# Self- and cross-attention block: q, k and v as three float32r products of split operands, the MLP's second layer in two halves, three halves of query stacks

## What was changed

- q, k and v of both attentions (not q of the cross-attention) are computed as three float32r products, hi·hi + lo·hi + hi·lo. The weights are split once at the start; ScalarE writes the high part of the transposed input from PSUM and VectorE the low part (`t1`, `tc`).
- The gain of the first layer norm is multiplied into the weights, and its bias folded into the biases of q, k and v by small products at the start.
- The second layer of the MLP is two products: `ma` over the first four chunks of `inner`, added to the residual by VectorE, and `m` over the last four, added too. `inner` has four places instead of eight. `of`, `oq` and the like are gone.
- The query stacks are a ring of three halves instead of four. The probabilities keep their eight places, where the raw weights lie at the start.
- The table of beats is new throughout.

```diff
-        inner = sb("inner", [P, FC, T])
+        inner = sb("inner", [P, FC // 2, T])
...
+            def split_by_feature(dst, w_hi, w_lo, at, src_hi, src_lo, low_ready, count):
+
+                some = slice(at, at + P)
+                for c in range(HC):
+                    pe.matmul(dst, w_hi[:, c, some], src_hi[:, c, :], start=(c == 0), stop=False)
+                for c in range(HC):
+                    pe.matmul(dst, w_lo[:, c, some], src_hi[:, c, :], start=False, stop=False)
+                pe.wait_ge(low_ready, count)
+                for c in range(HC):
+                    last = pe.matmul(dst, w_hi[:, c, some], src_lo[:, c, :], start=False, stop=(c == HC - 1))
+                return last
+
+            def split_by_token(dst, src_hi, src_lo, w_hi, w_lo, at, t, low_ready, count):
+
+                some, to = slice(t * P, (t + 1) * P), slice(at, at + H)
+                for c in range(HC):
+                    pe.matmul(dst, src_hi[:, c, some], w_hi[:, c, to], start=(c == 0), stop=False)
+                    pe.matmul(dst, src_hi[:, c, some], w_lo[:, c, to], start=False, stop=False)
+                pe.wait_ge(low_ready, count)
+                for c in range(HC):
+                    last = pe.matmul(dst, src_lo[:, c, some], w_hi[:, c, to], start=False, stop=(c == HC - 1))
+                return last
...
-                        last = by_feature(d, qkv_w, (name == "k1") * H + part * P, feat_a, halves)
+                        last = split_by_feature(d, qkv_hi, qkv_lo, (name == "k1") * H + part * P, feat_a_hi, feat_a_lo,
+                                                low_turned["t1"], (b + 1) * HC)
...
+                    elif name == "ma":
+                        pe.wait_ge(gelu_ready, b * PAIRS + PAIRS // 2)
+                        last = by_token(d[:, 0:H], inner, mlp_w, 0, part, FC // 2)
                     else:
                         pe.wait_ge(gelu_ready, (b + 1) * PAIRS)
-                        last = by_token(d[:, 0:H], inner, mlp_w, 0, part, range(FC // 2, FC), FC)
+                        last = by_token(d[:, 0:H], inner_at(blike, FC // 2, FC // 2), mlp_w[:, FC // 2:FC, :], 0, part, FC // 2)
...
+                    elif name in low_turned:
+                        n = b * HC + part + 1
+                        dve.wait_ge(turned[name], n)
+                        nc.vector.tensor_tensor(feat_a_lo[:, part, :], d, feat_a_hi[:, part, :].bitcast(F32), ALU.subtract
+                                                ).then_inc(low_turned[name], 1)
...
-                        wait(sp, scores_made, (n - 1) * BEATS - (BEATS // 2 if part == 0 else 0))
+                        wait(sp, scores_made, (2 * n + part + 1 - (QRING if name[0] == "q" else 4)) * (BEATS // 2))
```

More of the change, by code:

```diff
@@ L29 @@
 BF16 = mybir.dt.bfloat16
+F32R = mybir.dt.float32r
 ACT = mybir.ActivationFunctionType
@@ L114 @@
[L114 to L119, removed]
@@ L148, in planned @@
             off += OFFSET[name]
-            if name in ("ma", "m") and part == "3" and slot == "X":
-                off -= 1
             if 0 <= like + off < NB:
@@ L214, in items, with q_turn @@
                         yield name, part, blike, b, None, None
+def q_turn(n, half):
+    return (2 * n + half) % QRING
 def is_dense(name):
-    return name[0] != "o" and name not in ("M", "S", "PV", "R1", "R2", "R3", "L1", "u", "G", "y", "ma", "dR",
-                                           "dq1", "dk1", "dq2", "dk2", "dC", "dF", "dP")
+    return name not in ("M", "S", "PV", "R1", "R2", "R3", "L1", "u", "G", "y", "dR", "dq1", "dk1", "dq2", "dk2", "dC", "dF", "dP")
 STARTED, BEFORE, _count = {}, {}, {}
@@ L331, in block_kernel, with inner_at @@
         probs = sb("probs", [P, 2 * GH, WMAX])
+        raw = probs[:].rearrange("p h w -> p (h w)")
+        qkv_raw = raw[:, 0:HC * 3 * H].rearrange("p (c n) -> p c n", c=HC)
+        kv2_raw = raw[:, HC * 3 * H:HC * 5 * H].rearrange("p (c n) -> p c n", c=HC)
+        key_bias = raw[0:1, HC * 5 * H:HC * 5 * H + T]
+        key_rest = raw[0:1, HC * 5 * H + T:HC * 5 * H + 3 * T].rearrange("p (c t) -> p c t", t=T)
+        inner_last = raw[:, 0:FC // 2 * T].rearrange("p (c t) -> p c t", t=T)
+        def inner_at(blike, first, n=1):
+            of = inner_last if blike == NB - 1 and first >= FC // 2 else inner
+            return of[:, first % (FC // 2):first % (FC // 2) + n, :]
         o_turn = sb("o_turn", [P, T])
@@ L349, in block_kernel @@
         late_loaded = sem("late_loaded")
+        bias_folded = sem("bias_folded")
+        bias_added = sem("bias_added")
+        qkv_hi_made = sem("qkv_hi_made")
+        qkv_lo_made = sem("qkv_lo_made")
+        kv2_split = sem("kv2_split")
         const_rows_loaded = [sem(f"const_rows_loaded_{turn_}") for turn_ in range(2)]
@@ L371, in block_kernel @@
         turned = {n: sem(f"{n}_turned") for n in ("t1", "tc", "tx", "t2", "ta1", "ta2")}
+        low_turned = {n: sem(f"{n}_low_turned") for n in ("t1", "tc")}
         hi = {n: sem(f"{n}_hi") for n in stack_loaded}
@@ L416, in released @@
                 return attn_ready, at.n * NG + g + 1
+            if name in low_turned:
+                return low_turned[name], b * HC + part + 1
             if name in turned:
@@ L426, in released @@
                 return square_ready, b * FC + part + 1
+            if name == "ma":
+                return half_added, b * TB + part + 1
             return out_ready, b * TB + part + 1
@@ L451, in load @@
                 for dst, src in weights:
-                    sp.dma_start(dst[:], src.rearrange("(c p) n -> p c n", p=P)).then_inc(loaded, 16)
-            load(weights_loaded, (proj1_w, w_proj1), (kv2_w, w_kv2), (q2_w, w_q2))
+                    sp.dma_start(dst, src.rearrange("(c p) n -> p c n", p=P)).then_inc(loaded, 16)
+            load(weights_loaded, (proj1_w[:], w_proj1), (kv2_raw, w_kv2), (q2_w[:], w_q2))
             def constant_rows(turn_):
                 for half in range(2):
[L459 to L463, removed]
+                    queries, keys = q_stack[q_turn(turn_, half)], k_stack[turn_][half]
+                    rows_ = [(keys[STACK:KMAX, :, :], no_bias), (keys[KMAX:KALL, :, :], signs["minus"][0:2, :]),
+                             (keys[KALL:KSTEP, :, :], step_k[:, LAST["cross"]:LAST["cross"] + T])]
+                    if 2 * turn_ + half < QRING:
+                        rows_ += [(queries[STACK:KMAX, :, :], signs["plus"][:]), (queries[KALL:KSTEP, :, :], step_q)]
+                    for dst, src in rows_:
                         sp.dma_start(dst, src.unsqueeze(1).to_broadcast([src.shape[0], NH // 2, T])
@@ L547, in _, with ln1_b, fold_v_bias @@
             pe.wait_ge(ident_made, IDENT)
+            pe.wait_ge(col_loaded, 16)
             pe.wait_ge(qkv_loaded, 16)
+            def ln1_b(c):
+                return col[:, COLS["ln1_b"][0] + c:COLS["ln1_b"][0] + c + 1]
+            for part in range(2 * HC):
+                for c in range(HC):
+                    last = pe.matmul(pv_out[:, part:part + 1], qkv_raw[:, c, part * P:(part + 1) * P], ln1_b(c),
+                                     start=(c == 0), stop=(c == HC - 1))
+            last.then_inc(bias_folded, 1)
+            def fold_v_bias():
+                pe.wait_ge(bias_added, 1)
+                for c in range(HC):
+                    last = pe.matmul(pv_out[:, H:2 * H], ln1_b(c).to_broadcast([P, P]), qkv_raw[:, c, 2 * H:3 * H],
+                                     start=(c == 0), stop=(c == HC - 1))
+                last.then_inc(bias_folded, 1)
             def turn(dst, src, part, ready=None, before=0):
@@ L599, in body @@
                         half, head = head // (NH // 2), head % (NH // 2)
-                        queries, keys = q_stack[at.n % 2][half], k_stack[at.n % 2][half]
+                        queries, keys = q_stack[q_turn(at.n, half)], k_stack[at.n % 2][half]
                         W = widths(at.kind)
@@ L648, in body @@
                             last.then_inc(pv_done, 1)
[L649 to L657 removed]
+                    if not is_dense(name):
                         continue
[L659 to L660 removed]
+                    bank = claim()
+                    recent.append(item)
+                    k += 1
                     d = dense[:, bank, :]
[L662 to L671 removed]
                     if name == "MT":
@@ L689, in body @@
                     elif name in ("q1", "k1"):
+                        if name == "q1" and part == 0 and blike == 0:
+                            pe.wait_ge(qkv_hi_made, 2)
+                            pe.wait_ge(qkv_lo_made, 2)
                         pe.wait_ge(turned["t1"], (b + 1) * HC)
-                        last = by_feature(d, qkv_w, (name == "k1") * H + part * P, feat_a, halves)
+                        last = split_by_feature(d, qkv_hi, qkv_lo, (name == "k1") * H + part * P, feat_a_hi, feat_a_lo,
+                                                low_turned["t1"], (b + 1) * HC)
                     elif name == "q2":
```

(83 more changed lines are left out.)

156 lines of the change are left out of this document (71 added, 85 removed).

## The computation

```python
x = layer_norm(hidden, ln1_g, ln1_b)
q, k, v = split(x @ c_attn_w + c_attn_b)                    # 256 -> 768
a = softmax(q k^T / 4, causal) v
hidden = hidden + merge_heads(a) @ attn_proj_w + attn_proj_b
x = layer_norm(hidden, lnx_g, lnx_b)
q = x @ q_attn_w + q_attn_b
k, v = split(encoder_hidden @ x_kv_w + x_kv_b)              # 256 -> 512
a = softmax(q k^T / 4 + scorer_logits, key <= query + 2) v
hidden = hidden + merge_heads(a) @ x_proj_w + x_proj_b
x = layer_norm(hidden, ln2_g, ln2_b)
out = hidden + gelu(x @ fc_w + fc_b) @ mlp_proj_w + mlp_proj_b   # 256 -> 1024 -> 256
```

## Baseline

| what | value |
|---|---|
| time, median of 3 | 1122.12 us (1120.16 to 1122.63) |
| the profiled execution | 1120.36 us, span 1118.6 us |
| TensorE matmul busy | 1033.0 us, 92% |
| VectorE / ScalarE / GpSimd busy | 774.7 / 607.1 / 446.2 us |
| 300 to 600 us of the span: TensorE / VectorE / ScalarE busy | 296.46 / 231.07 / 177.18 us, granted clock 1.00 |
| 0 to 60 us: TensorE busy | 32.83 us, granted clock 0.83 |

### One profiled run, no edit

One profiled execution on the slowest core, in us unless ns is written; L12 is line 12 of the kernel. 1 busy time (PEld: TensorE's weight loads), 2 busy tenths in 40 slices (PEclk: granted clock), 3 DMA queues, 4 the chain that ended last, 5 costly groups with the idle time before them and its releaser, 6 DMA issues.

```text
span 1118.6 us, 20170 instructions
## 1 busy us (share of the span) xinstructions
PE 1033.0 (92%) x7104; PEld 628.3 (56%) x7104; DVE 774.7 (69%) x1898; ACT 607.1 (54%) x1154; POOL 446.2 (40%) x818
## 2 busy tenths in 40 slices
PE   5469898999999999999999999999999999898977
PEld 2234545565476646675476646675476645564545
DVE  3377757787886778767886778767886777565413
ACT  2036545565754576545755567545755575456523
POOL 5224354446442454535443454435443343324120
PEclk9689998999999999999999999999999999999989
DMA  5984656443734544424724543424724411500000
GB/s 172 122 127 72 152 85 99 77 57 54 103 62 59 82 58 79 72 47 55 105 55 67 82 58 75 68 50 60 106 49 72 64 38 54 73 11 2 15 5 19
DMA packets 58007, 77.28 MB, mean 69 GB/s; under 512 B 11813, under 2 KB 32373, under 8 KB 57846
## 3 DMA queue, kind: packets, MB, share of 16 engines
q1 hardware_dynamic: 57908, 76.00, 42.0%
HBM read 17.45 MB, written 4.19 MB: 19 GB/s over the span
## 4 chain that ended last, share of the span: by engine, by line
PE 70%; DVE 9%; ACT 8%; DMA 4%; issue 4%; SPq 2%; POOL 2%; DVEq 0%; ACTq 0%; POOLq 0%
PE dense L567 18%; PE dense L561 17%; PE pv_out L643 11%; PE scores L629 10%; PE max_scores L609 6%; DVE row_max L860 4%; PE max_scores L612 4%; PE dense L555 3%; ACT probs L749 2%; DMA q_stack<-parts_q 2%; DMA q_stack<-max_rows 2%; SPq L526 2%; ACT inner L775 1%; PE dense L678 1%; DVE rest_k L893 1%
## 5 line engine op out<-in xcount | busy, mean ns | idle before, releaser
L749 ACT ACTIVATE probs<-scores 128x512 f32<-128x512 f32 (+3 forms) x768 | 383.7, 532 | 274.1 <-PE scores L629 270.3
L860 DVE TENSOR_REDUCE row_max<-max_scores 128x1 f32<-128x512 f32 (+6 forms) x1024 | 444.7, 482 | 106.3 <-PE max_scores L612 105.3
L1028 POOL TENSOR_SCALAR_AFFINE_SELECT probs<-probs 128x256 f32<-128x256 f32 x512 | 216.7, 444 | 404.2 <-ACT probs L749 402.9
L629 PE MATMUL scores<-q_stack,k_stack 101*128 101x512 bf16 (+6 forms) x1024 | 267.5, 302 | 21.2 <-ACT probs L749 10.5
L609 PE MATMUL max_scores<-k_stack,q_stack 99*128 99x384 bf16 (+5 forms) x768 | 212.9, 278 | 20.0 <-DVE row_max L860 14.7
L612 PE MATMUL max_scores<-k_stack,q_stack 127*128 127x128 bf16 (+2 forms) x1024 | 184.4, 221 | 0.0
L643 PE MATMUL pv_out<-probs,v_ones 128*32 128x512 f32 (+6 forms) x2048 | 167.3, 444 | 0.0
L609 PEld LDWEIGHTS max_scores<-k_stack,q_stack 99*128 99x128 bf16 x768 | 74.9, 97 | 100.9 <-issue 51.7
L612 PEld LDWEIGHTS max_scores<-k_stack,q_stack 127*128 127x128 bf16 x1024 | 91.5, 99 | 68.1 <-issue 41.3
L561 PE MATMUL dense<-feat_b,fc_w 128*128 128x512 f32 x256 | 126.7, 613 | 2.7 <-ACT feat_b L758 1.5
L629 PEld LDWEIGHTS scores<-q_stack,k_stack 101*128 101x128 bf16 x1024 | 88.5, 97 | 67.3 <-ACT probs L749 27.8
(11 more groups left out here) (86 smaller groups left out, 1153.7 us busy)
## 6 DMA issues: line engine op xcount, KB each, us to landing
q_stack<-parts_q SPq DMA_DIRECT2D x192, 128.0 KB
k_stack<-parts_k SPq DMA_DIRECT2D x192, 128.0 KB, 5.4
x_in<-in_x SPq DMA_DIRECT2D x8, 512.0 KB, 5.5
x_in<-in_ctx SPq DMA_DIRECT2D x8, 512.0 KB, 8.5
hidden<-in_x SPq DMA_DIRECT2D x8, 512.0 KB, 4.5
out_y<-hidden SPq DMA_DIRECT2D x32, 128.0 KB, 1.7
k_stack<-inner SPq DMA_DIRECT2D x6, 208.0 KB
q_stack<-max_rows SPq DMA_DIRECT2D x64, 8.0 KB
```

The lines of the kernel that those rows point to most:

```text
L629: last = pe.matmul(scores[:, part % EXP_BANKS, c0:c0 + w], keys[0:KALL, head, kb * P:(kb + 1) * P], queries[0:KALL, head, q0:T], start=Tru ...
L749: nc.scalar.activation(probs[:, head % (2 * GH), c0:c0 + w], scores[:, part % EXP_BANKS, 0:w], ACT.Exp, scale=SCALE).then_inc(exp_done, 1)
L860: last = nc.vector.tensor_reduce(row_max[:, g % 2, c:c + 1], max_scores[:, part % MAX_BANKS, c0:c0 + W[q]], AX.X, ALU.max)
L1028: nc.gpsimd.affine_select(out=v, in_=v, compare_op=ALU.is_ge, fill=0.0, base=q0 - kb * P + LAST[at.kind], pattern=[[0, 2], [1, P]], channe ...
```

## Forecast, written ahead of the run

TensorE, its matmuls busy 92% of the span, was taken to bound the kernel. Terms: 24 (q, k) + 10 (v) + 2 (low-clock records) + 5 (end) - 2 (start) - 5 (waits) = 34 us saved, giving 1088 us, range 1070 to 1110.

## Measured

The edit hardly moved the run time (-0.35%).

The changed kernel takes 1117.59 us (median of 20 runs) against 1120.84 us, a ratio of 0.9965 with a 95% interval of 0.9953 to 0.9977: 3.3 us faster where 34 were forecast. The profiled execution took 1121.2 us with a span of 1119.5 us, so it is one of the longer ones; the twenty runs go from 1112.22 us at a mean granted clock of 0.983 to 1121.44 us at 0.974.

A forecast was written before the change was run, and what follows sets the result against it.

The forecast's parts named there:

- the gain of the products: q, k and v parts on TensorE: float32r at bf16 rate saves 24 us (q, k), 10 us (v), 2 us more (q, k).
- the cost of all the rest: Outside the products: 5 us less at the end, against 2 us of longer start and 5 us of waits.
- What bounds the kernel: Whole span: TensorE bounds, matmuls busy 92% against VectorE's 69%; columns taken off it should come off the time.
- The danger that the forecast named: q, k, v parts: float32r at float32 pace, 0.9 us more in each of 80, about 1190 us; slower given 0.08.
- VectorE's work: Each sequence: four subtractions and four half sums, some 38 us in all; with banks held longer, tighter beats give 5 us waits.
- The start: Kernel start: splitting the weights lengthens it by perhaps 2 us.
- The end: After the last gelu: only 32 MLP records need stand there instead of 56 (12.4 us), 5 us less.

## Afterwards

### Why the prediction was wrong

The forecast was 1088 us (1070 to 1110), 34 us faster; the kernel takes 1117.6 us, 3.3 us faster. The direction was right, the size was off by a factor of ten. Two sums failed: the gain of the products, forecast 36 us and measured 16.7, and the cost of all the rest, forecast about 2 us net and measured 13.7. The difference of those two measured numbers is 3.0 us, which is the 3.3 us measured, within the noise.

**What bounds the kernel.** That TensorE bounds it, and columns taken off it come off the time, was right: with the changed kernel's q, k and v put back to one plain float32 product each, and nothing else, it took 1134.3 us instead of 1117.6.

**The gain of the products (forecast 36 us).** This step was mis-sized. The forecast took 1.82 us for a float32 part of q or k and 1.32 us for three float32r products of it. The float32 part that it read was one of the dearest: its first two records start 0.53 us apart and the others 0.43, and a part in a stream takes 1.72 us. A float32r product of 512 columns takes 0.235 us, not the 0.22 us of bf16, and the first of a part 0.34 us, so six take 1.51 us. The v parts, 12 products of 256 columns 0.12 us apart, take 1.52 us, against 1.73 us as float32. The saving is some 0.2 us a part instead of 0.5 and 0.3, and with 10 parts in each of 8 sequences 16 us, as measured. The danger that the forecast named, a float32r product at the pace of a float32 record, 0.455 us, did not come. The Trainium skill ("FP8 and Floating Point Precision", TensorE Precision Notes) has a true float32 product as four passes through the array. The trace agrees: 0.86 us against 0.218 us for 512 bf16 columns. As an estimate by that page's count, three passes instead of four would save a quarter of 1.72 us, 0.43 us; about half of it was had, and the rest went into the slower pace and the longer first product.

**VectorE's work (forecast 5 us of waits).** About right by size: VectorE's busy time rose by 34.0 us (forecast 38), and in the old order of beats the subtractions alone cost 5.0 us (1111.3 to 1116.3 us). In the changed kernel they cost nothing that shows: without the subtractions, and with the half sums one column wide, it took 1118.7 us, and 635.0 us instead of 635.2 between the fourth and the fourteenth attention.

**What the forecast left out: the order of beats.** It put the new table at nothing and gave no reason. Half the inner tile forces the second half of the MLP into another slot, and everything else is laid anew around it. What that costs shows in one pair of attentions, the ninth and tenth, deep in the steady stretch, at full clock. A pair took 126.29 us in the kernel before. With nothing but three float32r products put in it took 123.95 us, with VectorE's subtractions too 124.56, with all the new work in the old order of beats 125.04, and in the changed kernel 126.88. So the products give 2.34 us a pair, the new work takes 1.09 back and the new order 1.84, and the steady stretch ends 0.6 us a pair slower than it was. TensorE meets six short waits of 0.2 to 0.6 us there that it didn't meet before, for VectorE, ScalarE and GpSimd in turn. Taking VectorE's additions away leaves all six; putting back the old order, with the eight places of the inner tile that it needs and four halves of query stacks, takes five of them away and brings one of 0.4 us. The ring of three isn't the reason: with four halves in the new order a pair takes 126.89 us. The new order and the half inner tile weren't separated. In exchange the new order is 9.0 us shorter up to the fourth attention (227.4 against 236.4 us), so over the whole kernel it neither wins nor loses (ratios to the kernel before 0.9965 and 0.9963). Why it is shorter there is not shown.

**The start (forecast 2 us).** In the old order the new work costs more there than forecast: the stretch up to the fourth attention takes 236.4 us with it and 235.2 us before, although 24 of the 80 parts lie in it, which are shorter by some 5 us at 0.2 us each. Three float32r products alone, in the kernel before, with one rounding of the weights at the start, made it 239.4 us, and the kernel gained 9 to 10 us instead of 16.7. TensorE ran at the lower of its two levels, 1.2 GHz, for some 68 us of that profile, for 65 us with all the new work in the old order, for 55 us in the changed kernel and for 44 us before, most of it in the first 180 us, where TensorE has the most idle time, and 10 us of it in the last 45 us. The Trainium skill ("TensorE: Matmul & The Clock Gate", Terms) puts the penalty of time at half rate at half of it. The runs agree: between the fastest and the slowest of twenty runs of the changed kernel the mean clock fell from 0.983 to 0.974, which is 20 us more at half clock, and the time rose by 9.2 us. But the clock doesn't explain the start: with the subtractions added to the three products the low level lasted some 14 us less up to the fourth attention, and the stretch took 239.6 us all the same. No run took the fold of the norm or the splitting of the weights away by itself, so their share is open.

**The end (forecast 5 us).** Failed. Only 32 records stand behind the last gelu instead of 56, but VectorE's sums of the first halves stand ahead of the last gelu in its order, so the gelu waits for them, some 4.5 us after its operands are there. From the transposes of the last sequence's MLP on, the end takes 37.8 us against 38.3 us.

**The main cause of the measured outcome**: three float32r products are worth 16.7 us here, less than half of the forecast 36, and what the change added to make room for them and to feed them costs 13.7 us, by the interval 9 to 15 (1134.3 us with plain products in their place, against 1120.5 us before). In the steady stretch the larger part of that cost is the new order with its half inner tile.

### What to carry to other kernels

Price a replaced product by the distance of starts inside a stream, from the second record to the last, not by the stretch around a group, which holds the change-over; and let a pass of another type be dearer than the cheapest one in the trace. When a change needs memory and a new order of work to be possible, the order is a term of the sum: compare the steady stretch and the start separately, since a total that doesn't move can hide 9 us lost in the five pairs of the one (1.84 us each) and 9 us won in the other. Check too that both stretches hold the same work. A wait that names an engine isn't always cured by giving that engine less to do: here the six short waits stayed when VectorE's additions were taken away, and five of them went with the old order of beats.

### What the runs showed of the hardware

A float32r product of 512 columns took 0.235 us in a stream, 8% more than bf16 (0.218 us), and one of 256 columns 0.12 us against 0.112 us; the first of a group of 512 took 0.34 us. Its weights load like float32's, in 0.188 us (float32: 0.190 us) against 0.098 us for bf16 (medians of the records). The Trainium skill ("TensorE: Matmul & The Clock Gate", Weight-path perf modes) has the fast weight load switched off for float32; the trace agrees, 0.190 us against 0.098, and the loads of float32r are as long as those of float32. Where a load of six parts of 128 KB was issued just ahead of an 8 KB one that the scores wait for, that wait was 10.4 us.
